# Moving the FP4 scale and its reciprocal from VectorE to GpSimd, with a rebuilt prologue and all activations quantised before the third stage

**Profile.** How to read it: one execution, slowest core, us unless ns; L and a number is a source line. 1 busy time by engine, 2 the same in 40 slices (tenths; PEclk the granted TensorE clock), 3 DMA queues, 4 the chain that set the end, 5 groups by cost and what they waited for, 6 DMA issues and landing times.

```text
span 2275.4 us, 27456 instructions; the slowest of 8 cores (2254.9 to 2275.4 us)
## 1 busy us (share of the span) xinstructions
PE 1935.4 (85%) x9094; PEld 886.0 (39%) x9094; DVE 1618.4 (71%) x2004; ACT 784.4 (34%) x995; POOL 379.0 (17%) x356
## 2 busy tenths in 40 slices
PE   1677777777669999999996798899998989999997
PEld 0233333333234444444442344444444434444443
DVE  1687778888458768866210587887888888888886
ACT  3366665455343354444220222222222222222221
POOL 1432213442342342233210000000000000000000
PEclk8888989999889999999998899999999989999998
DMA  9556665755545536544447833232333333333332
GB/s 282 161 183 201 186 210 169 220 175 156 135 122 151 151 101 184 144 139 102 116 93 143 175 71 87 78 90 70 88 93 89 70 87 82 81 81 81 82 81 63
DMA packets 373452, 288.62 MB, mean 127 GB/s; under 512 B 305344, under 2 KB 314560, under 8 KB 372288
## 3 DMA queue, kind: packets, MB, share of 16 engines
q1 hardware_dynamic: 364096, 278.47, 45.8%
q10 hardware_dynamic: 9216, 8.39, 1.1%
HBM read 153.63 MB, written 59.24 MB: 94 GB/s over the span
## 4 chain that ended last, share of the span: by engine, by line
PE 41%; DVE 17%; issue 17%; DMA 8%; ACT 6%; POOL 4%; SPq 4%; ACTq 1%; DVEq 0%; POOLq 0%
PE PS L866 14%; PE PS L908 8%; PE PS L691 7%; PE PS L708 5%; PE PS L648 4%; DVE q_am L195 4%; DVE xf L204 4%; DVE xf L884 2%; SPq L762 2%; DVE ob L223 2%; DMA xf<-x 1%; ACT sg L876 1%; DMA xf<-w_gate 1%; DMA phi_h<-pq 1%; POOL vr L392 1%
## 5 line engine op out<-in xcount | busy, mean ns | idle before, releaser
L207 ACT ACTIVATE gam<-xf 128x1024 bf16<-128x1024 f32 (+1 forms) x196 | 198.4, 1012 | 844.1 <-DVE xf L204 827.0
L495 PE MATMUL PS<-qkvT_s,xn1T 128*128 128x512 bf16 x1024 | 257.9, 412 | 122.5 <-ACT sq L501 65.9
L866 PE MATMUL PS<-wg,xqT 128*128 128x512 bf16 (+1 forms) x1536 | 322.7, 363 | 24.0 <-DMA xqT<-xq_h 23.9
L866 PE MATMUL PS<-wu,xqT 128*128 128x512 bf16 (+1 forms) x1536 | 319.9, 361 | 0.0
L908 PE MATMUL PS<-wdA,hqT 128*128 128x512 bf16 x1024 | 252.1, 409 | 65.9 <-ACT sg L876 59.8
L195 DVE TENSOR_REDUCE q_am<-xf 128x64 f32<-128x1024 f32 (+1 forms) x196 | 227.8, 1162 | 71.0 <-DMA xf<-w_gate 32.3
L217 DVE SCALAR_TENSOR_TENSOR xf<-gam,xf 128x1024 f32<-128x1024 bf16 (+1 forms) x196 | 236.2, 1205 | 49.0 <-ACT gam L207 48.2
L691 PE MATMUL PS<-xn2T,c1T_s 128*128 128x512 bf16 x1024 | 240.1, 390 | 28.3 <-DMA xn2T<-xn 21.0
L884 DVE TENSOR_TENSOR xf<-PS,sg 128x1024 f32<-128x1024 f32 (+1 forms) x96 | 108.9, 1134 | 197.6 <-ACT sg L876 158.8
L223 DVE SCALAR_TENSOR_TENSOR ob<-gam,q_sc 128x1024 bf16<-128x1024 bf16 (+1 forms) x196 | 236.8, 1208 | 0.6 <-DVE gam L220 0.5
L204 DVE SCALAR_TENSOR_TENSOR xf<-xf,q_rc 128x1024 f32<-128x1024 f32 (+1 forms) x196 | 234.3, 1195 | 0.2
(11 more groups left out here) (72 smaller groups left out, 1677.3 us busy)
## 6 DMA issues: line engine op xcount, KB each, us to landing
xa<-x SPq DMA_DIRECT2D x40, 512.0 KB, 5.2
xf<-x SPq DMA_DIRECT2D x32, 512.0 KB, 4.5
xr<-x SPq DMA_DIRECT2D x32, 512.0 KB, 4.6
out<-xr SPq DMA_DIRECT2D x32, 512.0 KB, 3.0
stg<-qkvT SPq DMA_DIRECT2D x24, 512.0 KB, 11.2
xx<-x SPq DMA_DIRECT2D x24, 512.0 KB, 4.9
xf<-w_gate SPq DMA_DIRECT2D x22, 512.0 KB, 5.8
xf<-w_up SPq DMA_DIRECT2D x22, 512.0 KB, 5.7
```

Source lines behind the costliest of these rows:

```text
L207: S.add("sc", lambda s: s.activation(gm_, y, AF.Abs, scale=BIG), waits=["q_y%d" % k, opt("q_out%d" % (k - 2))], ev="q_g%d" % k)
L495: S.add("pe", lambda pe, ic=ic: pe.matmul(bk, xn1T[:, t % 8, ic, :], qkvT[:, ic, D + 512 * gi:D + 512 * (gi + 1)], start=(ic == 0), stop=( ...
L866: S.add("pe", lambda pe, wts=wts, bi=bi, j=j, b0=b0, ic=ic: pe.matmul(bank(b0 + j, GB[bi][1]), xqT[t % 3][:, ic, :], wts[bi][:, ic, :], st ...
```

**Starting point.**

| what | value |
|---|---|
| time, median of 3 | 2273.3 us (2272.92 to 2497.27) |
| the profiled execution: its time, the span of its slowest core | 2276.98 us, 2275.4 us |
| TensorE busy, share of the span | 1935.4 us, 85% |
| VectorE busy | 1618.4 us, 71% |
| ScalarE busy | 784.4 us, 34% |
| GpSimd busy | 379.0 us, 17% |
| chain that ended last | PE 41%, DVE 17%, issue 17%, DMA 8%, ACT 6%, POOL 4% |

**Reference program.**

```python
def fp4_quant_dequant(x):                      # blocks of 16 along the last dim
    scale = max(abs(xb), axis=-1) / 6.0
    scale = maximum(scale, 1e-12)
    xn = xb / scale
    return GRID[searchsorted(MID, abs(xn))] * sign(xn) * scale

xn = layernorm(x)
# branch s: rmsnorm, qkv, phi(t) = exp(-0.5 t^2) on q and k, linear attention, proj, residual,
#           rmsnorm, 1024 -> 2048 gelu -> 1024, residual
s = attn_ref(xn, ...)
# branch g: three matmuls 1024 -> 2816 (gate, up) -> 1024 (down), FP4 on inputs and weights
g = silu(fp4_linear(silu(fp4_linear(xn, w_gate)) * fp4_linear(xn, w_up), w_down))
out = x + s * g                                # x is 32768 x 1024 f32
```

**Change tried.** The scale and the reciprocal of a task go to GpSimd, the second one as a power with exponent -1, and `period` has a shorter order. NXE is 32, so stage 3 quantises only hidden tiles. The nominal times given to `pump` change: in stage 1 from 1900, 800, 1900 to PA, in stage 2 from 800, 600, 2700 to PC. The prologue is rebuilt: x tiles 0 to 3 have buffers of their own, are transposed on TensorE rather than by DMA, the k part of tiles 0 to 3 is computed ahead of everything else, and the quantisation stream starts behind tile 3. `pq` has three buffers. The statistics of a tile and its normalisation are split, and both stand later in the round. The first two transposed input tiles of stage 3 are loaded at the start of the last block of stage 2.

```diff
-NXE = 22
+NXE = 32
+PA = (1550, 700, 1500)
+PC = (900, 700, 3000)
...
-            S.add("v", lambda v: v.tensor_scalar(sc_, am, 1.0 / 6.0, 1e-12, op.mult, op.max),
+            S.add("gp", lambda p: p.tensor_scalar(sc_, am, 1.0 / 6.0, 1e-12, op.mult, op.max),
                   waits=["q_am%d" % k, opt("q_out%d" % (k - 2))], ev="q_sc%d" % k)
-            yield 200
-            S.add("v", lambda v: v.reciprocal(rc, sc_), waits=["q_sc%d" % k], ev="q_rc%d" % k)
-            yield 700
+            S.add("gp", lambda p: p.tensor_tensor(rc, sc_, mone[:, 0:1].broadcast_to([P, nb]), op.pow),
+                  waits=["q_sc%d" % k, "mone", opt("q_y%d" % (k - 2))], ev="q_rc%d" % k)
...
-            for who in "aabababa" if a.n == 5 else "aababab":
+            for who in "aabbab" if a.n == 3 else "abbab":
...
-                a = (5 if "first" in cur else 4,
+                a = (3 if "first" in cur else 2,
                      stage1(k, cur["W"], cur.get("first"), cur["ev"]))
...
+        def turn_first(t):
+            c = t % 8
+            tp = PS[:, 512 * (6 + t % 2):512 * (7 + t % 2)].bitcast(BF16)
+            S.add("sc", lambda s: s.activation(xn1_of(t)[:], x_of(t)[:], AF.Identity,
+                                               scale=vr[t % 4][:, 0:1], bias=m1_r[:, c:c + 1]),
+                  waits=["mrs%d" % t, "x%d" % t], ev="xn1_%d" % t)
+            for ic in range(8):
+                S.add("pe", lambda pe, ic=ic: pe.transpose(
+                    tp[:, P * ic:P * (ic + 1)], xn1_of(t)[:, P * ic:P * (ic + 1)], ident[:]),
+                    waits=["xn1_%d" % t, "ident", opt("xn1T%d" % (t - 2))],
+                    ev="tp%d" % t if ic == 7 else None)
+            S.add("sc", lambda s: s.copy(xn1T[:, c, :, :].rearrange("p a b -> p (a b)"), tp),
+                  waits=["tp%d" % t], ev="xn1T%d" % t)
...
+        zero_acc(0)
+        for t in range(4):
+            kv_group(t, 0)
+            kv_group(t, 1)
         nw = 0
         for t in range(NT):
             for gi in range(4):
+                if t < 4 and gi < 2:
+                    continue
                 kv_group(t, gi)
-                if gi == 0 and t + 2 < NT:
-                    front(t + 2)
-                    if t + 4 < NT:
-                        load_x(t + 4)
-                pump(1900)
+                if t >= 4:
+                    pump(PA[0])
+                if t < 2:
+                    continue
+                if gi == 2 and t + 2 < NT:
+                    turn(t + 2)
+                    if t + 4 < NT:
+                        load_x(t + 4)
+                if gi == 3 and t + 3 < NT:
+                    stats(t + 3)
...
-            pump(800)
+            if t >= 3:
+                pump(PA[1])
...
                 for qc in range(8):
                     q_group(t // 4, qc)
-                    pump(1900)
+                    pump(PA[2])
...
         for s in range(NS):
             nxt = s + 1 < NS
+            if s + 1 == NS:
+                for e in wd_ev:
+                    need_task(e)
+                load_xqT(0)
+                load_xqT(1)
             for oc in range(16):
                 conv1(s, oc)
...
-                pump(800)
+                pump(PC[0])
...
-                    pump(2700)
+                    pump(PC[2])
```

More of the change, by code:

```diff
@@ L9 @@
 BF16 = mybir.dt.bfloat16
+I32 = mybir.dt.int32
 AF = mybir.ActivationFunctionType
@@ L106, in build @@
         mrs_all = keep("mrs_all", [P, NT], F32)
-        vv = [keep("vv%d" % i, [P, 2], F32) for i in range(2)]
-        vr = [keep("vr%d" % i, [P, 2], F32) for i in range(2)]
+        mone = keep("mone", [P, 1], F32)
+        vv_r = keep("vv_r", [P, 4, 2], F32)
+        vr_r = keep("vr_r", [P, 4, 2], F32)
+        vv = [vv_r[:, i, :] for i in range(4)]
+        vr = [vr_r[:, i, :] for i in range(4)]
         mhalf = keep("mhalf", [P, 2], F32)
@@ L123, in build @@
         WK = QZ + 49152
-        assert WK + 74592 <= 229368 - BASE, WK + 74592
+        assert WK + 74816 <= 229368 - BASE, WK + 74592
         projT = at("projT_s", [P, 8, D], BF16, W1)
@@ L142, in build, with x_of, xn1_of, kphi_of @@
         sq = at("sq", [P, 512], F32, WK + 61504)
-        pq = [at("pq%d" % i, [P, 512], BF16, WK + 63552 + 1024 * i) for i in range(2)]
+        pq = [at("pq%d" % i, [P, 512], BF16, o) for i, o in enumerate(
+            [WK + 63552, WK + 64576, WK + 73792])]
         wst = [at("wst%d" % i, [P, D], F32, WK + 65600 + 4096 * i) for i in range(2)]
-        zrow = at("zrow", [1, 390], BF16, WK + 73792)
+        xp4 = xa + [at("xp%d" % i, [P, D], F32, W3 + 4096 * i) for i in range(2)]
+        xn1p = xn1 + [at("xn1p%d" % i, [P, D], BF16, W3 + 8192 + 2048 * i) for i in range(2)]
+        kphip = [at("kphip%d" % i, [P, D], BF16, W3 + 12288 + 2048 * i) for i in range(4)]
+        it_i = at("it_i", [P, P], I32, W3 + 20480)
+        ident = at("ident", [P, P], BF16, W3 + 20992)
+        def x_of(t):
+            return xp4[t] if t < 4 else xa[t % 2]
+        def xn1_of(t):
+            return xn1p[t] if t < 4 else xn1[t % 2]
+        def kphi_of(t):
+            return kphip[t] if t < 4 else kphi[t % 2]
         gb = at("gb", [P, D], F32, WK + 32768)
@@ L340, in build @@
             tasks.append(xq_task(t))
-        for nm, t in (("s1", s1_fm), ("s2", s2_fm), ("c1b", c1b_fm)):
-            S.add("sy", lambda s, nm=nm, t=t: s.dma_start(out=t[:], in_=g[nm][:, :]),
-                  inc="SM", ev="ld_small")
         def load_x(t):
[L350 to L354, removed]
+            S.add("sy", lambda s: s.dma_start(out=x_of(t)[:], in_=g["x"][P * t:P * (t + 1), :]),
+                  waits=[opt("xn1_%d" % (t - 2)) if t >= 4 else None],
+                  inc="XA%d" % (t % 4), ev="x%d" % t)
         qk_order = [(ic, part) for part in (1, 2, 0) for ic in range(8)]
@@ L366, in cast_q @@
             dst = qkvT[:, ic, D * part:D * (part + 1)]
-            if n % 2 == 0:
+            if n % 2 == 0 and n < 8:
                 S.add("sc", lambda s: s.activation(dst, stg[n % 8][:], AF.Identity,
@@ L374, in cast_q, with stats @@
                       waits=["ql%d" % n, "ld_small"], ev="qc%d" % n)
-        def front(t):
+        def stats(t):
             b = t % 2
             c = t % 8
-            S.add("v", lambda v: v.bn_stats(bst[b][:, 0:6], xa[b][:, 0:512]),
+            xb = x_of(t)
+            S.add("v", lambda v: v.bn_stats(bst[b][:, 0:6], xb[:, 0:512]),
                   waits=["x%d" % t, opt("mv%d" % (t - 2))], ev="bs%da" % t)
-            S.add("v", lambda v: v.bn_stats(bst[b][:, 6:12], xa[b][:, 512:1024]), ev="bs%d" % t)
+            S.add("v", lambda v: v.bn_stats(bst[b][:, 6:12], xb[:, 512:1024]), ev="bs%d" % t)
             S.add("v", lambda v: v.bn_aggr(mv_all[:, 2 * t:2 * t + 2], bst[b][:]),
@@ L386, in front @@
             var = mv_all[:, 2 * t + 1:2 * t + 2]
-            S.add("gp", lambda p: p.tensor_scalar(vv[b][:, 0:1], var, (32.0 / C32) ** 2, None,
+            S.add("gp", lambda p: p.tensor_scalar(vv[t % 4][:, 0:1], var, (32.0 / C32) ** 2, None,
                                                   op.mult),
-                  waits=["mv%d" % t, opt("mrs%d" % (t - 2))], ev="vva%d" % t)
-            S.add("gp", lambda p: p.tensor_scalar(vv[b][:, 1:2], var, 1e-5, None, op.add),
+                  waits=["mv%d" % t, opt("mrs%d" % (t - 4)), "warm"], ev="vva%d" % t)
@@ L391, in front @@
+            S.add("gp", lambda p: p.tensor_scalar(vv[t % 4][:, 1:2], var, 1e-5, None, op.add),
                   ev="vv%d" % t)
-            S.add("gp", lambda p: p.tensor_tensor(vr[b][:], vv[b][:], mhalf[:], op.pow),
-                  waits=["vv%d" % t, "mhalf", opt("xn1_%d" % (t - 2))], ev="vr%d" % t)
-            S.add("gp", lambda p: p.tensor_scalar(m1_r[:, c:c + 1], mean, vr[b][:, 0:1], -1.0,
+            S.add("gp", lambda p: p.tensor_tensor(vr[t % 4], vv[t % 4], mhalf[:], op.pow),
+                  waits=["vv%d" % t, "mhalf", opt("xn1_%d" % (t - 4))], ev="vr%d" % t)
@@ L395, in front @@
+            S.add("gp", lambda p: p.tensor_scalar(m1_r[:, c:c + 1], mean, vr[t % 4][:, 0:1], -1.0,
                                                   op.mult, op.mult),
                   waits=["vr%d" % t, opt("xn1_%d" % (t - 8))], ev="m1_%d" % t)
-            S.add("gp", lambda p: p.tensor_copy(rstd_all[:, t:t + 1], vr[b][:, 1:2]),
+            S.add("gp", lambda p: p.tensor_copy(rstd_all[:, t:t + 1], vr[t % 4][:, 1:2]),
                   ev="rstd%d" % t)
             S.add("gp", lambda p: p.tensor_scalar(mrs_all[:, t:t + 1], mean,
-                                                  vr[b][:, 1:2], -1.0, op.mult, op.mult),
+                                                  vr[t % 4][:, 1:2], -1.0, op.mult, op.mult),
@@ L401, in front @@
                   ev="mrs%d" % t)
[L402 to L405, removed]
-                  waits=["xn1_%d" % t, opt("kv%d_3" % (t - 8)), opt("q%d_7" % (t // 4 - 2))],
-                  inc="XT%d" % (t % 2), ev="xn1T%d" % t)
@@ L409, in build, with turn @@
```

(106 more changed lines are left out.)

**Outcome.** The edit cost 80.0% of the run time.

The changed kernel takes 4091.6 us (median of 3; 4086.8 to 4093.9), 1.800 times the kernel before (95% interval 1.794 to 1.805). The prediction was 2090 us with a range of 2010 to 2300 us. One of the three executions of the kernel before, the one of 2497 us, fell in a slower state of the chip, and the ratio leaves it out. The profiled execution took 4093.85 us, with a span of 4092.3 us on its slowest core.

A forecast was written before the change was run, and what follows sets the result against it. Stages 1 and 3 were taken as held by TensorE waiting for ScalarE, which waits for VectorE's quantisation. Gains summed to 195 us, to about 2078; with part of the power showing, 2090 us, range 2010 to 2300.

The forecast's parts named there:

- gains of 195 us: Whole kernel: stage 3 80 us, stage 1 80, prologue 45, earlier input load 10, less 20 in stage 2; to about 2078 us.
- what would show of the power: Power on GpSimd: part of it was expected to show, so the forecast was 2090 us instead of about 2078.
- linear case: Power on GpSimd: 0.153 us per further column, 64 take 10.2 us, VectorE waits nearly 8; about 3100 us; chance of slower 0.31.
- gains and waits cancel: Power on GpSimd: at 5 us gains and waits would about cancel; at 3 us or less it is nearly hidden.
- 80 were forecast: Stage 3: about 600 of 1020 us run like the slower stretch; at the later pace they give back about 80 us.
- an earlier load of its input: Start of stage 3: loading the input earlier may give 10 us.
- 80 + 45: Stage 1: half of some 45 idle us in every 200 back, fewer tasks per round, 80 us; prologue: TensorE starts earlier, 45.
- fewer tasks in a round: Stage 1: fewer tasks in each round, counted within the 80 us gain over 430 us, without its own size.
- where 20 were forecast: Stage 2: ten tasks more, and VectorE waiting in GpSimd's queue, together a loss of 20 us.
- The warning about GpSimd's queue: Stage 2: VectorE will wait in GpSimd's queue behind the wide additions, within the 20 us loss.

**Why the prediction was wrong.**

**The main cause.** The reciprocal of a task's scales (64 columns of 128 partitions, 48 in 40 of the 196 tasks) takes 10.5 to 11.3 us as a power on GpSimd (8.0 to 8.8 us for 48 columns), in place of a reciprocal of 0.54 us on VectorE, and only some 2.5 us of other work stand between it and the VectorE step that needs it. VectorE waits 2238 us for it in all, ScalarE waits behind VectorE and TensorE behind ScalarE. With scale and reciprocal put back on VectorE and the rest of the change kept, the kernel took 2188 us instead of 4092; with these two operations moved in the kernel before, and none of the other parts but the step order, it took 4240 us. The length of the power is what costs: with the scale on GpSimd each time, the kernel took 2326 us with no column of the reciprocal there, 3175 us with half of them and 4092 us with all. In stage 3, where GpSimd does nothing else, the scale alone on GpSimd leaves 942 us, as with both operations on VectorE, and scale and power make it 1775 us. The other parts of the change are not to blame: together they make the kernel 4% faster.

**The step that failed: the power's length was taken as the less likely case.** The prediction summed gains of 195 us, to 2078 us, and gave 2090 us, which leaves 12 us for what would show of the power. This rests on the power running much faster per column in a long loop than in a short one. The linear case (0.153 us for each further column, 10.2 us for 64, 8 us of waiting in a task, about 3100 us) was set against it, with a chance of 0.31 for everything slower. The linear case is what the runs show: 0.567 us for one column and 0.720 for two, 5.5 us by the median for half of a task's columns, 8.0 us for 48 and 10.5 us for 64 where VectorE stands still. The trace before already had two durations that differ by one column, and no row that showed a cheaper column; the hope for one had no number behind it.

**The size of the linear case was also too small.** It counted 8 us of waiting for each task, the 10.2 us of the power less 2.4 us of other work, and three quarters of that as unhidden. On 2078 us these terms add up to some 3230 us and not 3100, and by them gains and waits cancel at a power of 3.7 us and not of 5 us, as the prediction has it; with the power on half of the columns, 5.5 us, the kernel took 3175 us. Measured were 11.4 us of waiting for each task. In the chain from the end of the reduction to the step that waits, in stage 3, the power took 11.29 us instead of 10.2, the scale 1.26 us (left out of the estimate) and the short gaps before the scale, the power and that step 0.4 us together; other work covered 2.5 us, which leaves a wait of 10.5 us. In stages 1 and 2 a task waits 12.7 and 13.5 us on average, though the power takes no more time there (means of 10.9 and 10.8 us for 64 columns, 11.1 in stage 3); the scale stands there behind GpSimd's additions and norm steps as well. And nearly all of the waiting showed, by stage:

| stage | tasks in the changed kernel | before, us | changed, us | both back on VectorE, us | VectorE's wait for the power, us |
|---|---|---|---|---|---|
| 1 with the prologue | 45 | 568 | 958 | 504 | 570 |
| 2 | 55 | 688 | 1359 | 734 | 740 |
| 3 | 96 | 1019 | 1775 | 942 | 928 |

Against the kernel with both back, the span is 1912 us longer, for 2238 us of waiting: 85%. Stage 3 shows why so little was hidden. A tile takes 54.6 us there in the changed kernel, with three waits of 10.5, 8.0 and 10.5 us; without them 25.6 us are left on VectorE (22.2 us of work and some shorter waits), and 942 / 32 = 29.4 us is the time of a tile where both operations are on VectorE and TensorE sets the pace. So VectorE had some 4 us of room in a tile, and 29 us of waits came into it. No run put more work between the power and the step that needs it. By an estimate from the trace that could not have brought a tile of stage 3 to 29.4 us: GpSimd is busy 1105.55 us there, 34.5 us for each of the 32 tiles, and 30.3 us even at the durations that it has while VectorE stands still (10.54 and 8.02 us for the power, 0.43 and 0.38 us for the scale).

**The gains forecast for the rest.** For everything but the power the prediction summed to 195 us. The kernel with both back gained 88 us, but it has on VectorE the 0.30 + 0.54 us of each task that the forecast had taken away, so it is no clean test of that sum. Stage 3 came near: 77 us less, where 80 were forecast and 10 for an earlier load of its input. Stage 1 with the prologue gave 64 us, where 80 + 45 were forecast; the 80 do not follow from their own working, since half of 45 idle us in every 200 is 48 us over the 430 us of the stage, and the rest was put down to fewer tasks in a round without a number. Stage 2 took 46 us more, where 20 were forecast: it got 55 tasks instead of 36, and the forecast had counted ten more.

**The warning about GpSimd's queue** was right in kind and too small. The prediction said that VectorE would wait in stage 2 behind GpSimd's wide additions, within those 20 us. With only the scale left on GpSimd the kernel took 2326 us, 138 us over the one with both back. By spans, stage 1 took 32 us more and stage 2 112 us more, where the scale stands behind GpSimd's additions and norm steps (274 us of waits in 56 places); in stage 3, where GpSimd is free, 96 handovers cost 0.7 us.

**What to carry to other kernels.**

A per-column duration from two small shapes of the same operation is evidence: its product for the new shape is the main case until a row shows a better rate, and if the product doesn't fit into the work that stands between producer and consumer, the forecast is "slower". Compare the wait not with the idle share of the engine but with its room in one period of the stage (here 4 us in a tile of 29.4), and the new engine's whole work with that period too (34.5 us of GpSimd in a tile here). And a short operation handed to an engine that runs in order waits for everything in front of it there, with that engine's own waits included.

**What the runs showed of the hardware.**

GpSimd's power costs by the column, with no better rate in a longer loop up to 64: 0.567 us for one, 0.720 for two, 8.0 for 48 and 10.5 for 64 while VectorE stands still. From one column to two that is 0.153 us, from 48 to 64 it is 0.157 us for each. A plain two-input addition of 1024 columns takes GpSimd 2.34 us, 2.3 ns for each column, so a column of the power costs about 70 additions. Three rows of the changed kernel in a stretch in which VectorE waits, and the power's durations in the whole kernel:

```profile
1576.37 2.34 POOL L661 TENSOR_TENSOR xa<-xa,gb 128x1024 f32<-128x1024 f32 x1 [12.94 <-ACT xa L657]
1578.79 0.43 POOL L221 TENSOR_SCALAR q_sc<-q_am 128x64 f32<-128x64 f32 x1
1579.37 10.54 POOL L223 TENSOR_TENSOR q_rc<-q_sc,mone 128x64 f32<-128x64 f32 x1
...
L223 POOL TENSOR_TENSOR q_rc<-q_sc,mone x196: 8021/10792/11295, 73.7 to 4058.9; 128x64 f32<-128x64 f32 x156, 128x48 f32<-128x48 f32 x40
```

The Trainium skill's GPSIMD Engine Reference, section "3.1 Elementwise — side-by-side cycle accounting", gives some 2.6 cycles for an element of a two-input `tensor_tensor`, measured there on an addition; at the 1.2 GHz of its section "1. Specifications" that is 2.2 ns, and the addition here agrees (2.3 ns). An estimate worked out from that figure of the Trainium skill for 64 columns is 0.14 us; the power measures 10.5 us, so the figure does not carry over from an addition to a power.

GpSimd and VectorE also hold each other up. The GpSimd scale of 64 columns takes 0.43 us where VectorE waits and 1.26 us beside VectorE's two-input steps, and the power of 64 columns 10.5 and 11.3 us. A VectorE step of 1.22 us took 3.14 us while a GpSimd addition ran from 838.21 to 840.55 us. In the whole trace of the changed kernel VectorE's two-input steps of 1024 columns took 1.21 to 1.23 us where no GpSimd instruction ran beside them, and a median of 3.0 us in the 21 that ran 0.8 us or more beside a GpSimd operation of 1024 columns. The Trainium skill's GPSIMD Engine Reference, section "1. Specifications", says that GpSimd's interfaces to SBUF, the memory that both work in, are shared with VectorE, with contention where a VectorE instruction has two inputs there; these durations fit that.
